# Attention over a context: a resident context, keys and scores from one set of matmuls, scores scaled on VectorE

### What does this kernel compute?

```python
xn = layernorm(ctx, ln_x_g, ln_x_b)              # 4 x 2048 x 128
ln = layernorm(layernorm(x), ln_l_g, ln_l_b)     # 4 x 128 x 128
q = ln @ W_q
kv = concatenate([xn @ W_kv, ln @ W_kv], axis=1)
k, v = kv[..., :128], kv[..., 128:]
# two heads of 64
qn = rmsnorm(q, q_gamma) * SCALE
kn = rmsnorm(k, k_gamma)
sim = einsum('bhid,bhjd->bhij', qn, kn)
sim = where(mask, sim, neg)
attn = softmax(sim)
x = x + (attn @ v) @ W_out + b_out
x = x + linear_attention(layernorm(x))
x = x + experts(layernorm(x))                    # top 2 of 8
```

### Which lines change?

The context, its normalised tiles and their statistics now stay in SBUF for all 64 tiles, loaded by six DMAs with no wait on buffers, and all loops are unrolled. The context is worked off in 32 units of two tiles. One fp32r operand of 384 columns holds the key weights and both heads' query-key products, split in a high and a low part, so three matmuls per tile give keys and scores together, a bank for each tile; three pairs of banks go round in a ring, which the work on latents and weights uses too, between units. The transposed group is rounded straight from PSUM by ScalarE, and VectorE subtracts the low part. The reciprocal root of the key sums is a `pow` on GpSimd. VectorE multiplies the scores of a unit by it into SBUF, and ScalarE exponentiates the unit's 512 columns in one instruction. LayerNorm statistics are turned into scales once for each chunk of 4 to 16 tiles; GpSimd normalises three tiles of a group and VectorE one. At the start only batch 0 of the latents is worked through; the others follow between units. The work behind the context (layers 2 and 3) keeps its order.

```diff
+TU = 2
...
+LAG = 3
...
+AFTER = {2: "q", 4: "qT", 6: "qw", 9: "ql", 12: "sim", 15: "sum", 18: "w2", 21: "g2"}
+RING = []
+for _u in range(NU):
+    RING.append(_u)
+    if _u in AFTER:
+        RING.append(AFTER[_u])
+PLACE = {user: n for n, user in enumerate(RING)}
...
+        xctx = sb("xctx", [P, NT, P])
+        zt = sb("zt", [P, NT, P])
...
+        R = ps("R", [P, 6, 512])
...
+        CHUNKS = [(0, 4), (4, 8), (8, 16), (16, 32), (32, 48), (48, 64)]
...
+            def rsqrt(dst, src):
+                n = src.shape[1]
+                return nc.gpsimd.tensor_tensor(dst, src, mhalf[:, 0:n], ALU.pow)
...
+            def unit_rsqrt(u):
+                pool.wait_ge(s_kss, u + 1)
+                rsqrt(nr[:, u, :], kss[:, u, :]).then_inc(s_nr, 1)
...
+                if g < NG:
+                    pool.wait_ge(s_lns, chunk_of(g) + 1)
+                    for t in (pool_tiles(g)[0:2] if u % 2 == 0 else pool_tiles(g)[2:3]):
...
+            def high_part(g):
+                act.wait_ge(s_T, g + 1)
+                nc.scalar.copy(zTh[:, g % 2], pT[:]).then_inc(s_hi, 1)
+            def square(u):
+                act.wait_ge(s_KS, u + 1)
+                nc.scalar.activation(ksq[:, u % 2, :].rearrange("p (t d) -> p t d", d=P), pair(u)[:, :, 0:P],
+                                     ACT.Square).then_inc(s_sq, 1)
+            def probabilities(u):
+                act.wait_ge(s_sc, u + 1)
+                nc.scalar.activation(prob[:, u % 5].rearrange("p t n -> p (t n)"), ss[:, u % 2, :], ACT.Exp,
+                                     bias=guard[:, 0:1]).then_inc(s_P, 1)
...
+            for u in range(NU):
+                b = u // UPB
+                if u >= UPB + LAG and (u - LAG) % UPB == 0:
+                    batch_sums(b - 1)
+                square(u)
...
+                if u % 2 == 0 and u // 2 + 1 < NG:
+                    high_part(u // 2 + 1)
...
+                if u > 0:
+                    probabilities(u - 1)
...
+                if u in (4, 12, 20):
+                    chunk_rsqrt(3 + u // 8)
...
-            def keys(b, i):
-                g, k = GPB * b + i, i % 2
-                pe.wait_ge(s_Tc, g + 3)
-                if not (isinstance(b, int) and g + 2 < 2):
-                    pe.wait_ge(s_Ksq, g + 1)
-                for t in range(TG):
-                    last = mm(pK[k][:, t * P:(t + 1) * P], zT[:, k, t, :], wproj[:, 2, :])
-                last.then_inc(s_K, 1)
...
+            def keys_and_scores(u):
+                b, k = u // UPB, u // 2 % 2
+                free(u)
+                if u == 0:
+                    pe.wait_ge(s_ql, 1)
+                if u == UPB:
+                    pe.wait_ge(s_ql, 3)
+                    pe.wait_ge(s_wkb, 2)
+                pe.wait_ge(s_hi, u // 2 + 1)
+                at = [bank(u, t)[:, 0:QW] for t in range(TU)]
+                hi_, lo_ = [[z[:, k, u % 2 * TU + t, :] for t in range(TU)] for z in (zTh, zTl)]
+                for t in range(TU):
+                    mm(at[t], hi_[t], qh[:, b, :], start=True, stop=False)
+                    mm(at[t], hi_[t], ql[:, b, :], start=False, stop=False)
+                pe.wait_ge(s_lo, u // 2 + 1)
+                for t in range(TU):
+                    last = mm(at[t], lo_[t], qh[:, b, :], start=False, stop=True)
+                last.then_inc(s_KS, 1)
...
+            for u in range(NU):
+                keys_and_scores(u)
+                if u % 2 == 0 and u // 2 + 1 < NG:
+                    transposes(u // 2 + 1)
+                if u >= LAG:
+                    sums(u - LAG)
...
+            def chunk_scales(n):
+                c = slice(*CHUNKS[n])
+                if n < 3:
+                    dve.wait_ge(s_cpow, n + 1)
+                else:
+                    dve.wait_ge(s_cvar, n + 1)
+                    dve.wait_ge(s_cln, 2 * (n - 2))
+                    link(newton(cvar[:, c], cy[:, c], (ct0[:, c], ct1[:, c]), cpow[:, c]))
...
+            def low_part(g):
+                dve.wait_ge(s_hi, g + 1)
+                v.tensor_tensor(zTl[:, g % 2], pT[:], zTh[:, g % 2].bitcast(F32), ALU.subtract).then_inc(s_lo, 1)
...
+            def sums_of_squares(dst, src, ready, n, done):
+                dve.wait_ge(ready, n)
+                link(v.tensor_reduce(dst, src.rearrange("p (n d) -> p n d", d=DH), AX.X, ALU.add))
+                v.tensor_scalar(dst, dst, SSQ_MIN, None, ALU.max).then_inc(done, 1)
...
+            def scaled_scores(u):
+                dve.wait_ge(s_nr, u + 1)
+                v.tensor_tensor(ss[:, u % 2, :].rearrange("p (t h n) -> p t h n", t=TU, h=H),
+                                pair(u)[:, :, P:QW].rearrange("p t (h n) -> p t h n", h=H),
+                                nr[:, u, :].rearrange("p (t h o) -> p t h o", t=TU, o=1).to_broadcast([P, TU, H, P]),
+                                ALU.mult).then_inc(s_sc, 1)
...
+            for u in range(NU):
+                g = u // 2
+                sums_of_squares(kss[:, u, :], ksq[:, u % 2, :], s_sq, u + 1, s_kss)
+                if u > 0:
+                    scaled_scores(u - 1)
+                if u % 2 == 0 and g + 1 < NG:
+                    low_part(g + 1)
+                if u == 0:
+                    chunk_variance(2, stats)
+                    chunk_scales(2)
+                if u % 2 == 1 and g + 2 < NG:
+                    for t in vector_tiles(g + 2):
+                        normalise(t, chunk_of(g + 2))
...
+                if u in (1, 2, 3, 4):
+                    stats = chunk_stats(3, range(TPB + 4 * (u - 1), TPB + 4 * u))
...
+                if u in (4, 12, 20):
+                    chunk_variance(3 + u // 8, stats)
+                if u in (4, 12, 20):
+                    chunk_scales(3 + u // 8)
...
```

More of the change, by code:

```diff
@@ L41 @@
 TG = 4
+TU = 2
 TPB = S2 // P
-GPB = TPB // TG
-NG = B * GPB
+NT = B * TPB
+NG = NT // TG
+NU = NT // TU
+UPB = NU // B
+LAG = 3
+QW = P + H * P
 LN_EPS = 1e-5
@@ L83, in build @@
         wexp = sb("wexp", [P, E, P])
-        mask8 = sb("mask8", [P, B, TPB], U8)
-        maskf = sb("maskf", [P, B, TPB])
+        mask8 = sb("mask8", [P, NT], U8)
+        maskf = sb("maskf", [P, NT])
+        amat = sb("amat", [P, 2, P])
+        wproj = sb("wproj", [P, 2, P])
+        wT = sb("wT", [P, 2, 2, P])
+        vo = sb("vo", [P, 2, H, P + 1])
+        gcol = sb("gcol", [P, 1])
+        mhalf = sb("mhalf", [P, TPB])
+        warm = sb("warm", [P, 512])
+        xctx = sb("xctx", [P, NT, P])
+        zt = sb("zt", [P, NT, P])
+        bst = sb("bst", [P, NT, 6])
+        lnt = sb("lnt", [P, 4, NT])
+        cmean = sb("cmean", [P, NT])
+        cvar = sb("cvar", [P, NT])
+        cpow = sb("cpow", [P, NT])
+        cl, cy, ct0, ct1 = [sb(n, [P, NT]) for n in ("cl", "cy", "ct0", "ct1")]
+        rs = sb("rs", [P, NT])
+        nm = sb("nm", [P, NT])
+        zTh = sb("zTh", [P, 2, TG, P], F32R)
+        zTl = sb("zTl", [P, 2, TG, P], F32R)
+        qh = sb("qh", [P, B, QW], F32R)
+        ql = sb("ql", [P, B, QW], F32R)
+        ksq = sb("ksq", [P, 2, TU * P])
+        kss = sb("kss", [P, NU, TU * H])
+        nr = sb("nr", [P, NU, TU * H])
+        ss = sb("ss", [P, 2, TU * H * P])
+        prob = sb("prob", [P, 5, TU, H * P])
         xin = sb("xin", [P, B, P])
@@ L233, in build @@
                 "var2", "rsq2", "z3", "T3", "T3c", "logit", "logc", "dif", "exp", "we", "e", "scaled",
-                "sum", "acc")}
+                "sum", "acc", "b2")}
         PARTS = [(0, B // 2), (B // 2, B)]
-        o_banks = [pT[:].rearrange("p t d -> p (t d)"), pK[0][:, :], pK[1][:, :]]
+        K0, K1 = [blocks(bank(NU - 3, k)) for k in range(2)]
+        SA, SB_ = [blocks(bank(NU - 2, k)) for k in range(2)]
+        SC, SD = [blocks(bank(NU - 1, k)) for k in range(2)]
+        PT, PY = pT[:], blocks(pY[:])
@@ L266, in has_keys, with group_tiles, pool_tiles @@
[L266 to L276, removed]
+        def group_tiles(g):
+            return [g * TG + t for t in range(TG)]
+        def pool_tiles(g):
+            return group_tiles(g)[0:2] if g == 0 else group_tiles(g)[0:3]
@@ L279, in _, with vector_tiles, pool_done, vector_done @@
+        def vector_tiles(g):
+            return group_tiles(g)[2:4] if g == 0 else group_tiles(g)[3:4]
+        def pool_done(g):
+            return sum(len(pool_tiles(i)) for i in range(g + 1))
+        def vector_done(g):
+            return sum(len(vector_tiles(i)) for i in range(g + 1))
+        def chunk_of(g):
+            return [n for n, (a, z) in enumerate(CHUNKS) if a <= g * TG < z][0]
+        block = ctx.enter_context(nc.Block())
         @block.sync
         def _(sp):
-            sp.dma_start(xin[:], x.rearrange("b s d -> s b d")).then_inc(s_x, 16)
@@ L282, in _ @@
[L282 to L292, removed]
@@ L294, in _, with load_ctx @@
-            load(-1, 0)
-            sp.dma_start(w1b[:], second).then_inc(s_w1b, 16)
-            load(-1, 1)
-            sp.dma_start(w2[:], later).then_inc(s_w2, 16)
[L298 to L302, removed]
```

(211 more changed lines are left out.)

860 lines of the change are left out of this document (378 added, 482 removed).

### What does the profiler show before the change?

One profiled execution on the slowest core, in us unless ns is written; L12 is line 12 of the kernel. 1 busy time (PEld: TensorE's weight loads), 2 busy tenths in 40 slices (PEclk: granted clock), 3 DMA queues, 4 the chain that ended last, 5 costly groups with the idle time before them and its releaser, 6 DMA issues.

```text
span 141.2 us, 2871 instructions
## 1 busy us (share of the span) xinstructions
PE 124.3 (88%) x718; PEld 98.1 (69%) x718; DVE 108.0 (77%) x485; ACT 91.6 (65%) x265; POOL 60.8 (43%) x127
## 2 busy tenths in 40 slices
PE   5949799998998988899989799889699998689981
PEld 2238575686887876797788598778599996455550
DVE  1295787879999999799999799999563468683890
ACT  3024758996686876976966977968897924132290
POOL 3001345452745836747638549449357022000070
PEclk9995999999999999999999999999999999999998
DMA  3970100102102022021021134000000000000002
GB/s 70 303 265 0 45 31 17 62 0 77 63 13 79 3 71 75 2 74 62 13 74 41 33 100 122 0 0 0 0 0 5 2 0 0 0 0 0 7 0 74
DMA packets 5020, 6.30 MB, mean 45 GB/s; under 512 B 385, under 2 KB 2705, under 8 KB 5010
## 3 DMA queue, kind: packets, MB, share of 16 engines
q1 hardware_dynamic: 4832, 5.97, 12.9%
q10 hardware_dynamic: 146, 0.20, 0.8%
q0 software_dynamic: 32, 0.01, 0.0%
HBM read 5.92 MB, written 0.26 MB: 44 GB/s over the span
## 4 chain that ended last, share of the span: by engine, by line
DVE 41%; PE 27%; issue 16%; ACT 7%; DMA 4%; DVEq 1%; POOL 1%; ACTq 0%; POOLq 0%
DVE stt L844 9%; DVE bst L838 7%; PE pY L721 5%; DMA xin<-x 4%; DVE stt L841 3%; ACT prob L415 2%; ACT wex L543 2%; DVE stt L845 2%; PE pT L811 2%; DVE mk L915 2%; PE pS L654 1%; DVE nb L847 1%; DVE masked L947 1%; PE pS L577 1%; DVE zl L878 1%
## 5 line engine op out<-in xcount | busy, mean ns | idle before, releaser
L415 ACT ACTIVATE prob<-pS,guard,nr 128x128 f32<-128x128 f32 x128 | 48.0, 468 | 0.2 <-PE pS L615 0.2
L336 POOL TENSOR_SCALAR zt<-xctx,rs,nm 128x127 f32<-128x127 f32 x64 | 29.2, 466 | 40.2 <-DVE nm L952 32.8
L721 PE MATMUL pY<-prob,zt 128*128 128x256 f32 x128 | 30.8, 383 | 1.5 <-ACT y L443 1.5
L721 PEld LDWEIGHTS pY<-prob,zt 128*128 128x128 f32 x128 | 23.0, 190 | 4.7 <-ACT y L443 1.3
L317 POOL TENSOR_TENSOR zTl<-zT,zTh 128x256 fp32r<-128x256 f32 x32 | 22.7, 729 | 6.5 <-ACT zTh L439 6.5
L597 PE MATMUL pK<-wproj,zT 128*128 128x128 f32 x128 | 18.2, 285 | 4.5 <-DVE zT L932 4.5
L597 PEld LDWEIGHTS pK<-wproj,zT 128*128 128x128 f32 x128 | 15.6, 191 | 7.7 <-DVE zT L932 4.7
L611 PE MATMUL pS<-qwh,zTh 128*128 (+1 forms) x64 | 18.9, 306 | 0.0
L612 PE MATMUL pS<-qwl,zTh 128*128 (+1 forms) x64 | 17.4, 282 | 0.0
L615 PE MATMUL pS<-qwh,zTl 128*128 (+1 forms) x64 | 15.8, 288 | 0.0
L844 DVE SCALAR_TENSOR_TENSOR stt<-bst 128x4 f32<-128x4 f32 x17 | 13.9, 816 | 0.1
(11 more groups left out here) (210 smaller groups left out, 202.1 us busy)
## 6 DMA issues: line engine op xcount, KB each, us to landing
xctx<-ctx SPq DMA_DIRECT2D x16, 256.0 KB, 3.1
wexp<-experts SPq DMA_DIRECT2D x1, 512.0 KB, 5.2
w<-later SPq DMA_DIRECT2D x1, 324.0 KB, 5.5
w<-first SPq DMA_DIRECT2D x1, 259.0 KB, 5.5
xin<-x SPq DMA_DIRECT2D x1, 256.0 KB, 5.3
out<-xmid SPq DMA_DIRECT2D x1, 256.0 KB, 2.3
bc<-bcast ACTq DMA_DIRECT2D x1, 196.0 KB
w1b<-second SPq DMA_DIRECT2D x1, 128.0 KB, 5.6
```

What stands on the lines that cost most here:

```text
L336: nc.gpsimd.tensor_scalar(zt[:, i, t, 0:P - 1], xctx[:, i, t, 0:P - 1], rs[:, i % 2, t:t + 1], nm[:, i % 2, t:t + 1], ALU.mult, ALU.add).t ...
L415: last = nc.scalar.activation(prob[:, k, n // H, (n % H) * P:(n % H + 1) * P], pS[k % 2][:, n, :], ACT.Exp, bias=guard[:, 0:1], scale=nr[: ...
L721: last = mm(pY[:, 0:H * P], zt[:, i, t, :], prob[:, i, t, :], start=(i == 0 and t == 0), stop=(i == GPB - 1 and t == TG - 1))
```

### How fast was the old version?

| | |
|---|---|
| time, median of 3 runs | 143.91 us (142.34 to 144.18) |
| profiled execution: span | 141.2 us |
| TensorE (PE) busy | 124.3 us (88%) |
| VectorE (DVE) busy | 108.0 us (77%) |
| ScalarE (ACT) busy | 91.6 us (65%) |
| GpSimd (POOL) busy | 60.8 us (43%) |
| chain that ended last, by engine | DVE 41%, PE 27%, issue 16%, ACT 7%, DMA 4% |
| granted TensorE clock, mean | 0.985 |
| DMA, mean | 45 GB/s |

### What happened to the run time?

New time over old: 1.116, so slower.

The kernel takes 160.18 us (median of 4 runs, 159.65 to 162.41) after the change and 143.56 us before it, in the same comparison: a ratio of 1.116, 95% interval 1.108 to 1.124. It became slower by 16.6 us.

A forecast was written before the change was run, and what follows sets the result against it. The prediction took the unit cycle of VectorE and ScalarE, slowed by other work, to bound the middle: 16 us start + 86 middle + 3 last unit + 26 layers 2 and 3 = 131, plus 2.7 outside the span: 134 us, range 125 to 145.

The forecast's parts named there:

- 32 units at 2.7 us: Middle of the kernel: 32 units of some 2.7 us each would take 86 us.
- the cycle of a unit: Middle, VectorE and ScalarE: reduce, floor, scale 1.25 us, exponential 0.6, square of the next unit 0.4; about 2.3 us a unit.
- statistics and copies for the other batches: Middle: this extra work would push a unit from about 2.3 us to some 2.7 us.
- VectorE's own work: Middle: VectorE would need 4.7 us a group or a little less, 2.3 us a unit.
- the first unit's sums: Ahead of the middle: these sums would start near 16 us.
- the 86 us forecast for the middle: Middle: the whole stretch of 32 units at 2.7 us each would take 86 us.
- The head start: Start: one batch of latents instead of four, smaller first loads and no Ln/Exp trips would bring first sums near 16 us.
- The way to slower that the prediction named: Middle: fixed engine order and dearer pow make units 3.2 us, middle 102 us, time 150 us; slower by over 2%: 0.15.
- the part behind the context: Layers 2 and 3, after the middle: the remaining 26 us would be left alone by the change.
- VectorE's 512 columns: VectorE in the middle: a pass over 512 columns would cost about 0.69 us.

### Why was the prediction wrong?

134 us had been forecast, 125 to 145, and 160.18 us were measured.

**The main cause.** The kernel works off its context in 32 units of two tiles, and the whole loss lies in that middle part, which grew from 87.5 to 104.7 us. The change took the work on latents and weights out of the part ahead of the context and put it, with the statistics of whole chunks, between units whose engines wait for each other in a circle. With that work left out alone the kernel took 147.4 us instead of 160.2 us; with the statistics of the last 48 tiles left out alone 152.3 us; with one tile moved ahead of a pow on GpSimd alone 155.9 us; with all three 128.2 us. But for the moved tile, these runs leave out work that the kernel must do, and their gains overlap, so they show what each piece costs in this order, not how the 16.6 us divide among them. No engine was busier than 77% of the span.

**The step of the sum that failed first: 32 units at 2.7 us.** The prediction had the cycle of a unit right (sums, floor, scaling, exponential, square of the next unit, about 2.3 us): with the three pieces named above left out, a unit took 2.34 us. It then added 0.4 us a unit for "statistics and copies for the other batches". The real addition, with the late tile in it, was 1.01 us a unit (3.35 us against 2.34 us), 31.4 us over 31 steps. The error was to sum durations of VectorE and ScalarE as if their idle time took the rest up. VectorE's own work was even a little less than forecast, 69.7 us in the middle, 4.35 us a group against 4.7 us. By its own terms the forecast missed by 4 us ahead of the first unit's sums (20.0 us instead of 16 us) and by 23 us from there to the last unit's sums (31 steps in 106.7 us, where 2.7 us each make 83.7 us).

**TensorE had no term in the sum.** In the middle it was busy for 85.3 us after the change, as the trace counts it, and for 80.7 us before; and it has 41% of the chain that ended last, more than any other engine. The work on the other batches and the weights takes 14.0 us of it there, about as much as leaving that work out gained (12.7 us). How much of these 12.7 us is TensorE's own time, and how much are waits for the dependent pieces in turn (product, copy, transposes, product, copy), no run separates. Even without any wait between engines, the units and this work need some 82 us of TensorE, an estimate from 68.1 us with all three pieces left out and those 14.0 us; so the 86 us forecast for the middle left it hardly a gap.

**A second cycle was overlooked.** GpSimd normalised the third tile of a group behind the pow of an odd unit, though the tile doesn't depend on it. TensorE's transposes waited for the tile, and stand ahead of the next scores in its program. That made 5.24 us a group (two units) where the cycle of VectorE and ScalarE alone allowed 4.73 us. The change as written showed this order; the prediction only looked at GpSimd's busy time.

**The head start didn't come.** The first unit's sums had been put near 16 us. Its squares were ready at 16.8 us, but VectorE came to them at 20.0 us, since the scales of a chunk, the guard (the bias of the exponentials) and eight tiles of statistics stood ahead of them in its program. From the chain of the kernel after (start, duration):

```profile
18.50 1.55 DVE bst L886 x8
20.05 0.33 DVE kss L923
...
21.72 0.18 DVE cvar L897
...
21.96 1.65 POOL cpow L344
...
23.63 0.18 DVE rs L909
```

Between the first sums and the first scaling (24.5 us) stood the variances of the third chunk and their pow of 1.65 us. The first exponential began at 25.3 us with one batch of queries made; before, at 25.8 us with all four. The head as a whole thus became half a microsecond shorter, while the work moved out of it cost 12.7 us in the middle.

**The way to slower that the prediction named** (each unit waits for a round trip, with pow dearer than thought, 3.2 us a unit and 150 us) was the right kind with the wrong term. The unit took 3.35 us, yet with the pow replaced by a multiplication of a fifth of its duration the kernel still took 157.4 us in one execution. The chance of 0.15 for slower was too low for a circle through four engines with a fixed order.

**What held:** the part behind the context stayed (28.0 and 27.8 us). VectorE's 512 columns took 0.68 us and 256 columns 0.42 us, as taken from the rows. And the place of the scaling was neutral: with it put back into ScalarE's exponentials the time was 159.6 us.

**What stays open.** How far the ring of PSUM banks, which is one pair shorter for the units behind each piece of other work, makes up the 12.7 us, rather than the work itself, was not measured. Nor was a kernel tried that keeps all the work and places it better.

TensorE's clock adds its part. In two windows of the kernel after, five microseconds each (stretch, its length, busy time and instructions of PE, PEld, DVE, ACT and POOL, granted clock, DMA share, GB/s):

```profile
40.00:45.00 5.00, 2.11 (x11) 1.54 (x9) 3.21 (x16) 1.80 (x5) 2.24 (x4) 1.00 0.00 0
45.00:50.00 5.00, 5.00 (x19) 3.32 (x18) 1.87 (x4) 1.69 (x3) 2.00 (x4) 0.66 0.00 0
```

After a stretch in which TensorE was busy for 2.1 us of 5 (the turn of unit 4 held it up), the mean granted clock of the next was 0.66, part of it at 1.2 GHz and part at 2.4 GHz, its two levels; the next sums of two tiles took 1.71 us in the chain instead of 0.86 us. The Trainium skill says in "TensorE: Matmul & The Clock Gate", section "What's actually happening", that the slow level is the default state and activity releases it. The trace agrees in kind: 2.11 us busy, then 0.66. The clock was also down from 27.5 to 32.5 us (0.63 and 0.68 in its halves), behind a stretch in which TensorE waited 4.4 us for a tile. With the three pieces left out it stayed at 1.00 in the whole middle, so their 32.0 us hold this loss too. No run isolated it. An estimate: the missing share of the clock in these two stretches adds up to 3.4 us, at most that much of the 16.6 us.

### What carries over to other kernels?

Ahead of any sum, follow one unit round all engines in the order of their programs, and ask of each wait what stands before it in the same queue without being needed. Idle time that is left over from waits doesn't take up work for nothing: here side work cost 12.7 us between the units, and the start without it was 0.5 us shorter. Then sum the work of every engine over the stretch, TensorE's too, for that is the floor below the cycle. A run that leaves suspects out one by one, and then all together, shows both the bare cycle (2.34 us a unit) and how far the gains of the suspects overlap.

### What did the runs show of the hardware that had not been expected?

The duration of the pow on GpSimd grows steeply with the number of elements in a partition: 0.57 us for 1, 0.69 us for 2, 1.01 us for 4, 1.33 us for 6 and 1.65 us for 8, that is about 0.16 us an element on some 0.37 us. A multiplication of 4 elements there took 0.22 us. Two of its rows in the kernel after:

```profile
L344 POOL TENSOR_TENSOR lrs<-lvar,mhalf 128x1 f32<-128x1 f32 x1 | 0.6, 566 | 3.6 <-DVE lvar L872 3.6
...
L344 POOL TENSOR_TENSOR cpow<-cvar,mhalf 128x8 f32<-128x8 f32 x1 | 1.6, 1637 | 0.3 <-DVE cvar L897 0.3
```

At eight elements a single pow of 1.65 us is longer than ScalarE's Ln and Exp with VectorE's three refining operations for 16 elements (from 70.13 to 71.29 us, 1.2 us).

One exponential of 512 columns from SBUF took 0.72 us, and four of 128 columns from PSUM in a row 1.41 us in the chain, although each of the four is shown with 0.47 us: they overlap.
